# Another order of the calls on four engines, over eight batches of an audio tower

### What does this kernel compute?

```python
h = relu(conv8(x * filt) @ W_k + b_k)             # 504 tokens of 64 channels
# attention of 8 heads, rank 4
z = layernorm(layernorm(h)) * ln1_g + ln1_b
xm = z @ Wx + bx
q, k, v = softmax(xm @ Wq, -1), softmax(xm @ Wk, tokens), xm @ Wv
fx = (q @ (k.T @ v)) @ Wo + bo + layernorm(h)
z2 = layernorm(fx) * ln2_g + ln2_b
h = h + fx + gelu(z2 @ W1 + b1) @ W2 + b2         # hidden width 256
# eight experts, width 128, the best two per token by the router
z3 = layernorm(layernorm(h)) * gamma + beta
w = softmax of the top 2 of (z3 @ Wr + br), spread over 8
h = h + sum_e w[e] * (gelu(z3 @ W1[e] + b1[e]) @ W2[e] + b2[e])
```

### What was edited?

The order of the calls is another on GpSimd, ScalarE, VectorE and TensorE. The functions, their waits, the buffers and SyncE's list of loads and stores are the same, and every call of before is still made once. The lists are long; the diff is cut to the start of each, where the set-up of the weights is mixed with the first batches, and to a part of TensorE's list that the text speaks of, and to its end.

```diff
@@ gpsimd @@
-            a_rstd(0); a_rstd(1); bet_weights(); residual(0); mlp_weights(); a_rstd(2); router_weights()
-            residual(1); b_rstd(0); fx_plus_h1(0); a_rstd(3); residual(2); fx_plus_h1(1); b_rstd(1)
-            expert_weights(); m_rstd(0); a_rstd(4); residual(3); b_rstd(2); fx_plus_h1(2); residual(4); m_rstd(1)
+            a_rstd(0); a_rstd(1); residual(0); bet_weights(); mlp_weights(); a_rstd(2); fx_plus_h1(0); residual(1)
+            b_rstd(0); a_rstd(3); router_weights(); expert_weights(); b_rstd(1); residual(2); m_rstd(0); a_rstd(4)
+            residual(3); fx_plus_h1(1); b_rstd(2); fx_plus_h1(2); a_rstd(5); residual(4); m_rstd(1); sum_first(0)
...
@@ scalar @@
-            x_high(0); copy_late_taps(0); mlp_weights(); x_high(1); tokens(0); z_high(0); copy_late_taps(1)
-            x_high(2); copy_zT(0); tokens(1); x_high(3); key_query_logits(0); key_exp(0); copy_late_taps(2)
-            z_high(1); query_exp(0); x_high(4); tokens(2); router_weights(); expert_weights(); copy_qT(0)
+            x_high(0); x_high(1); copy_late_taps(0); tokens(0); mlp_weights(); x_high(2); z_high(0)
+            copy_late_taps(1); x_high(3); copy_zT(0); tokens(1); key_query_logits(0); key_exp(0); copy_late_taps(2)
+            router_weights(); query_exp(0); tokens(2); expert_weights(); z_high(1); x_high(4); copy_qT(0)
...
@@ vector @@
-            conv_weights(); x_low(0); gained_bias(); windows(0); logit_weights(); logit_bias_row(); x_low(1)
-            a_stats(0); logit_bias(); a_mean_variance(0); a_center(0); bias_by_head(); value_output_weights()
-            a_normed(0); z_low(0); windows(1); value_row_weights(); x_low(2); a_stats(1); a_mean_variance(1)
+            conv_weights(); x_low(0); x_low(1); windows(0); gained_bias(); logit_weights(); a_stats(0)
+            a_mean_variance(0); a_center(0); logit_bias_row(); logit_bias(); bias_by_head(); a_normed(0)
+            value_output_weights(); z_low(0); x_low(2); windows(1); x_low(3); value_row_weights(); a_stats(1)
...
@@ tensor @@
-            conv_high(0); conv_low(0); bias_gain(); logit_weights(); logit_bias_row(); turn_tokens(0); logit_bias()
-            value_output_weights(); conv_high(1); conv_low(1); value_row_weights(); turn_z(0); turn_tokens(1)
-            key_query_logits(0); conv_high(2); turn_queries(0); conv_low(2); turn_keys(0); value_row_bias()
+            conv_high(0); conv_low(0); bias_gain(); logit_weights(); turn_tokens(0); logit_bias_row(); conv_high(1)
+            logit_bias(); value_output_weights(); conv_low(1); turn_z(0); value_row_weights(); turn_tokens(1)
+            key_query_logits(0); conv_high(2); conv_low(2); turn_queries(0); turn_keys(0); value_row_bias()
             key_sums(0); turn_tokens(2); mlp_bias(); turn_key_sums(0); conv_high(3); value_rows(0)
-            turn_query_parts(0); conv_low(3); turn_z(1); attend(0); key_query_logits(1); turn_tokens(3)
-            turn_queries(1); conv_high(4); turn_keys(1); conv_low(4); key_sums(1); turn_z2(0); expert_bias()
-            turn_key_sums(1); mlp_hidden(0, 0); turn_query_parts(1); value_rows(1); turn_tokens(4); mlp_hidden(0, 1)
-            turn_z(2); attend(1); mlp_out(0); key_query_logits(2); turn_mlp(0); router_bias(); conv_high(5)
-            conv_low(5); turn_queries(2); turn_keys(2); key_sums(2); turn_z2(1); turn_key_sums(2); turn_z3(0)
-            value_rows(2); mlp_hidden(1, 0); route(0); hidden(0, 0); hidden(0, 1); turn_query_parts(2)
-            mlp_hidden(1, 1); hidden(0, 2); outputs(0, 0); attend(2); turn_z(3); mlp_out(1); hidden(0, 3)
-            turn_tokens(5); hidden(0, 4); turn_mlp(1); key_query_logits(3); conv_high(6); turn_gates(0)
+            turn_query_parts(0); conv_low(3); attend(0); turn_z(1); expert_bias(); key_query_logits(1)
+            turn_tokens(3); turn_queries(1); conv_high(4); turn_keys(1); conv_low(4); turn_z2(0); key_sums(1)
+            router_bias(); turn_key_sums(1); turn_query_parts(1); mlp_hidden(0, 0); value_rows(1); turn_tokens(4)
+            mlp_hidden(0, 1); turn_z(2); attend(1); mlp_out(0); key_query_logits(2); turn_mlp(0); conv_high(5)
+            turn_queries(2); turn_keys(2); key_sums(2); conv_low(5); turn_key_sums(2); turn_z2(1); turn_z3(0)
+            value_rows(2); turn_tokens(5); hidden(0, 0); mlp_hidden(1, 0); route(0); turn_query_parts(2)
+            hidden(0, 1); mlp_hidden(1, 1); hidden(0, 2); attend(2); turn_z(3); hidden(0, 3); hidden(0, 4)
...
-            spread_gates(6, 2); outputs(6, 3); spread_gates(6, 3); hidden(7, 0); route(7); hidden(7, 1)
-            hidden(7, 2); turn_result(6); hidden(7, 3); hidden(7, 4); turn_gates(7); outputs(7, 0)
+            spread_gates(6, 1); outputs(6, 2); spread_gates(6, 2); turn_z3(7); outputs(6, 3); spread_gates(6, 3)
+            hidden(7, 0); route(7); hidden(7, 1); hidden(7, 2); hidden(7, 3); turn_result(6); hidden(7, 4)
...
```

More of the change, by code:

```diff
@@ L445, in sum_rest @@
                 pool.tensor_tensor(at(sum_all, b)[:], at(sum0, b)[:], at(sum1, b)[:], ALU.add).then_inc(S["sum_all"], 1)
-            a_rstd(0); a_rstd(1); bet_weights(); residual(0); mlp_weights(); a_rstd(2); router_weights()
-            residual(1); b_rstd(0); fx_plus_h1(0); a_rstd(3); residual(2); fx_plus_h1(1); b_rstd(1)
-            expert_weights(); m_rstd(0); a_rstd(4); residual(3); b_rstd(2); fx_plus_h1(2); residual(4); m_rstd(1)
[L450 to L454, removed]
+            a_rstd(0); a_rstd(1); residual(0); bet_weights(); mlp_weights(); a_rstd(2); fx_plus_h1(0); residual(1)
+            b_rstd(0); a_rstd(3); router_weights(); expert_weights(); b_rstd(1); residual(2); m_rstd(0); a_rstd(4)
+            residual(3); fx_plus_h1(1); b_rstd(2); fx_plus_h1(2); a_rstd(5); residual(4); m_rstd(1); sum_first(0)
+            sum_rest(0); b_rstd(3); fx_plus_h1(3); m_rstd(2); a_rstd(6); sum_first(1); sum_rest(1); residual(5)
+            m_rstd(3); b_rstd(4); sum_first(2); residual(6); sum_rest(2); a_rstd(7); fx_plus_h1(4); m_rstd(4)
+            sum_first(3); residual(7); fx_plus_h1(5); sum_rest(3); b_rstd(5); b_rstd(6); sum_first(4); fx_plus_h1(6)
+            m_rstd(5); sum_rest(4); fx_plus_h1(7); b_rstd(7); m_rstd(6); sum_first(5); sum_rest(5); m_rstd(7)
+            sum_first(6); sum_rest(6); sum_first(7); sum_rest(7)
         @block.scalar
@@ L603, in _ @@
[L603 to L632, removed]
@@ L633, in _ @@
-            outputs(7, 1); hidden(7, 6); hidden(7, 7); outputs(7, 2); outputs(7, 3)
+            x_high(0); x_high(1); copy_late_taps(0); tokens(0); mlp_weights(); x_high(2); z_high(0)
+            copy_late_taps(1); x_high(3); copy_zT(0); tokens(1); key_query_logits(0); key_exp(0); copy_late_taps(2)
+            router_weights(); query_exp(0); tokens(2); expert_weights(); z_high(1); x_high(4); copy_qT(0)
+            copy_late_taps(3); copy_zT(1); x_high(5); key_query_logits(1); tokens(3); key_exp(1); z_high(2)
@@ new lines, in _ @@
+            query_exp(1); z2_high(0); copy_late_taps(4); x_high(6); copy_z2T(0); mlp_hidden(0, 0); copy_qT(1)
+            tokens(4); mlp_hidden(0, 1); copy_zT(2); mlp_out(0); key_query_logits(2); key_exp(2); z_high(3)
+            z2_high(1); query_exp(2); z3_high(0); copy_late_taps(5); x_high(7); copy_z3T(0); copy_z2T(1)
+            mlp_hidden(1, 0); hidden(0, 0); copy_qT(2); hidden(0, 1); hidden(0, 2); gate_tanh(0); copy_zT(3)
+            mlp_hidden(1, 1); key_query_logits(3); hidden(0, 3); hidden(0, 4); tokens(5); mlp_out(1); outputs(0, 0)
@@ new lines, in _ @@
+            hidden(0, 5); z2_high(2); copy_wT(0); query_exp(3); key_exp(3); outputs(0, 1); copy_z2T(2); hidden(0, 6)
+            z3_high(1); outputs(0, 2); hidden(0, 7); mlp_hidden(2, 0); z_high(4); copy_late_taps(6); outputs(0, 3)
+            copy_qT(3); copy_z3T(1); hidden(1, 0); hidden(1, 1); mlp_hidden(2, 1); hidden(1, 2); copy_zT(4)
+            gate_tanh(1); mlp_out(2); hidden(1, 3); tokens(6); key_query_logits(4); outputs(1, 0); hidden(1, 4)
+            hidden(1, 5); copy_wT(1); outputs(1, 1); z_high(5); z2_high(3); hidden(1, 6); hidden(1, 7); z3_high(2)
@@ new lines, in _ @@
+            query_exp(4); key_exp(4); outputs(1, 2); copy_z2T(3); copy_z3T(2); copy_late_taps(7); outputs(1, 3)
+            hidden(2, 0); mlp_hidden(3, 0); copy_qT(4); hidden(2, 1); mlp_hidden(3, 1); gate_tanh(2); tokens(7)
+            mlp_out(3); hidden(2, 2); outputs(2, 0); copy_zT(5); hidden(2, 3); hidden(2, 4); copy_wT(2)
+            outputs(2, 1); hidden(2, 5); hidden(2, 6); key_query_logits(5); z3_high(3); hidden(2, 7); z2_high(4)
+            outputs(2, 2); copy_z3T(3); key_exp(5); copy_z2T(4); outputs(2, 3); query_exp(5); hidden(3, 0)
@@ new lines, in _ @@
+            hidden(3, 1); mlp_hidden(4, 0); hidden(3, 2); gate_tanh(3); mlp_hidden(4, 1); mlp_out(4); z_high(6)
+            hidden(3, 3); outputs(3, 0); hidden(3, 4); copy_qT(5); copy_wT(3); hidden(3, 5); outputs(3, 1)
+            hidden(3, 6); copy_zT(6); z3_high(4); hidden(3, 7); outputs(3, 2); key_query_logits(6); copy_z3T(4)
```

(91 more changed lines are left out.)

97 lines of the change are left out of this document (40 added, 57 removed).

### Where does the old version spend its time?

The page is one execution under the profiler, slowest core; times in us unless marked ns, Lnnn a source line. Parts: engine busy times, 40 slices in busy tenths (PEclk is TensorE's granted clock), DMA queues, the critical chain, the costliest instruction groups (busy, mean ns, idle before and its releaser), DMA issues.

```text
span 226.1 us, 3966 instructions
## 1 busy us (share of the span) xinstructions
PE 204.1 (90%) x1122; PEld 127.6 (56%) x1122; DVE 153.3 (68%) x705; ACT 152.0 (67%) x270; POOL 91.9 (41%) x99
## 2 busy tenths in 40 slices
PE   0699999899989999999999999989989999998941
PEld 0486777587667566565665474656556545536411
DVE  1345668864888587899398778978696885756221
ACT  1240548554575898789887987895996797874720
POOL 8403074560715414714661563441455156124041
PEclk9985799785785999999999999997999999997995
DMA  5447120000000000010001001001000100100101
GB/s 117 111 130 168 41 84 1 3 1 0 0 4 0 1 0 0 4 23 1 0 4 23 0 3 23 1 1 26 0 1 0 23 3 0 26 0 3 23 0 23
DMA packets 13525, 4.95 MB, mean 22 GB/s; under 512 B 11264, under 2 KB 12480, under 8 KB 13504
## 3 DMA queue, kind: packets, MB, share of 16 engines
q1 hardware_dynamic: 12560, 4.63, 8.9%
q10 hardware_dynamic: 944, 0.07, 0.3%
HBM read 3.67 MB, written 1.03 MB: 21 GB/s over the span
## 4 chain that ended last, share of the span: by engine, by line
PE 85%; DVE 5%; ACT 3%; issue 2%; ACTq 2%; POOL 2%; POOLq 1%; DVEq 0%
PE bank L1280 13%; PE bank L1120 13%; PE bank L1121 9%; PE bank L1162 5%; PE bank L1163 4%; PE bank L1167 4%; PE bank L1211 4%; PE bank L1286 4%; PE bank L1115 4%; PE bank L1292 2%; PE bank L1236 2%; PE bank L1217 2%; PE bank L1250 2%; PE bank L1224 2%; DVE yg L879 2%
## 5 line engine op out<-in xcount | busy, mean ns | idle before, releaser
L579 ACT ACTIVATE eg<-bank,eb 128x504 f32<-128x504 f32 x64 | 42.4, 676 | 11.0 <-PE bank L1121 10.7
L1280 PE MATMUL bank<-eg,ew 128*64 128x504 f32 x128 | 34.2, 613 | 0.4 <-ACT y_ev L597 0.4
L879 DVE TENSOR_TENSOR yg<-y_ev,bank 128x504 f32<-128x504 f32 x32 | 21.6, 675 | 16.1 <-ACT y_ev L597 9.1
L1120 PE MATMUL bank<-z3T,ew_hi 128*128 128x504 f32 x64 | 30.4, 476 | 0.0
L410 POOL TENSOR_TENSOR a_rs<-a_var,minus_half 126x8 f32<-126x8 f32 x8 | 14.7, 1841 | 35.3 <-DVE a_var L960 35.3
L1121 PE MATMUL bank<-z3T,ew_lo 128*128 128x504 f32 x64 | 26.4, 413 | 0.0
L597 ACT ACTIVATE y_ev<-bank,eb 128x504 f32<-128x504 f32 x32 | 21.7, 678 | 7.0 <-PE bank L1280 6.5
L1162 PE MATMUL bank<-x_hi,wc_hi 128*128 128x508 f32 x32 | 16.1, 503 | 7.8 <-DVE x_lo L732 7.8
L399 POOL TENSOR_TENSOR b_rs<-b_var,minus_half 126x4 f32<-126x4 f32 x8 | 9.0, 1122 | 28.4 <-DVE b_var L897 28.4
L437 POOL TENSOR_TENSOR sum<-yg 128x504 f32<-128x504 f32 x8 | 10.3, 1284 | 19.9 <-DVE yg L879 10.6
L1120 PEld LDWEIGHTS bank<-z3T,ew_hi 128*128 128x128 f32 x64 | 13.0, 203 | 9.3 <-issue 6.4
(11 more groups left out here) (192 smaller groups left out, 497.1 us busy)
## 6 DMA issues: line engine op xcount, KB each, us to landing
x_sb<-in_x SPq DMA_DIRECT2D x8, 256.0 KB, 3.1
out<-o_sb SPq DMA_DIRECT2D x8, 126.0 KB
ew_raw<-in_L_ffn_W SPq DMA_DIRECT2D x2, 256.0 KB, 3.7
wk_sb<-in_L_tok_W_k SPq DMA_DIRECT2D x1, 256.0 KB, 3.5
ew<-in_L_ffn_W SPq DMA_DIRECT2D x1, 256.0 KB, 3.2
wxT<-in_L_attn_Wx SPq DMA_DIRECT2D x2, 64.0 KB, 3.1
w_raw<-in_L_attn_W SPq DMA_DIRECT2D x2, 64.0 KB, 3.0
g_col<-in_L_attn_ln_g SPq DMA_DIRECT2D x4, 0.2 KB, 2.8
```

Of the source, the lines that this page charges most:

```text
L579: act.activation(eg[e % 4][:], cols(BH[e % 2]), ACT.Gelu, bias=eb1[:, e:e + 1]).then_inc(gelu[e], 1)
L879: dve.tensor_tensor(yg[j][:], y_ev[j % 2][:], cols(BW), ALU.mult).then_inc(gated[j], 1)
L1120: pe.matmul(dst, w_hi, data, start=True, stop=False)
L1280: ins = pe.matmul(BY[s * C:(s + 1) * C, 0:NT], ew2[:, 2 * j + s, :], eg[(2 * j + s) % 4][:], start=True, stop=True)
```

### How fast was the old version?

| what | value |
|---|---|
| median of 3 runs | 226.0 us |
| profiled execution | 227.8 us, span 226.1 us |
| mean granted TensorE clock | 0.904 |
| TensorE busy | 204.1 us (90%) |
| VectorE busy | 153.3 us (68%) |
| ScalarE busy | 152.0 us (67%) |
| GpSimd busy | 91.9 us (41%) |
| chain that ended last, TensorE's share | 85% |

### What was predicted before the run?

TensorE was taken to bound the kernel. From 226.0 us, 3 us came off (1 us idle time, 2 us clock) and 1.5 us was added for new waits: 224.5 us, range 220.5 to 228.5.

### Faster or slower?

New time over old: 0.9627, so faster.

The new order takes 218.97 us (four runs, 216.44 to 222.2) against 226.62 us: ratio 0.9627, 95% interval 0.9525 to 0.9729, so 3.7% faster (3.4%, or 7.7 us, by the medians). Run again later, the same program took 217.0 us (six runs, 213.24 to 220.22), ratio 0.9551 (0.9423 to 0.9679). The old order's times lie between 223.0 and 228.0 us. Both orders spread widely, and the profiled execution of the old one (227.8 us) is near the top of its range, which has to be kept in mind when the first two traces are compared.

The account below looks back on a forecast made before the run.

Parts of the forecast that it names:

- 1 us less idle time: TensorE's waits between the first matmul and the last product, some 6 us idle in all: 1 us less.
- 2 us from the clock: TensorE's granted clock, 0.73 and 0.87 from 45.2 to 90.4 us, withholding 9 us: 2 us won back.
- 1.5 us for new waits: New waits caused by the new order, above all in the first 70 us: 1.5 us given back.
- its list of what a new order can win: With TensorE's matmuls unchanged, only three things: waits between matmuls, the wait at the end and the granted clock.
- TensorE bounds the kernel.: Whole kernel: TensorE is the bound, busy 204.1 of 226.1 us.
- TensorE has hardly an idle moment in the middle of the span: From 67.8 to 90.4 us TensorE is busy 22.60 of 22.60 us.
- two dips with a wait ahead of them: TensorE idle 0.94 and 0.97 us, at 39.5 to 45.2 and 62.0 to 67.8 us, ahead of the reduced clock.
- The bias products as filling: Weight-only expert_bias and router_bias go behind turn_z(1), ahead of turn_key_sums(1), where TensorE waited; no size of their own.
- x_high(1) and x_low(1) moved into idle time: Both go where ScalarE and VectorE idled; x_low(1) stood at 16.05 us before batch 0's statistics; no size of their own.
- The strongest way to the other side: b_rstd(0) and z_high(1) queued later: TensorE gaps of about 1 us, half clock after each, 229 us; slower by over 1%: 0.24.

### Why was the prediction right in its direction and too small?

The prediction was 224.5 us, between 220.5 and 228.5: 1 us less idle time and 2 us from the clock, less 1.5 us for new waits. Measured were 218.97 us. The step that failed is its list of what a new order can win: waits, the wait at the end and the clock, and nothing else. It left out that TensorE can do the same matmuls at the same clock in less time, which was worth 3.1 us and more, and it priced the clock at 2 us where it gave back 3.3 to 4.5.

The measured gain of 7.7 us by the medians (9.1 us between the two traces) has two causes, and both come from the order.

**1. At the same full clock TensorE does the same work in 3.1 us less, behind about 80 us. This is shown.** Two kernels with different orders ran through this part without any fall of the clock: one with the old order there (it had the new order until 47 us), one with the new order (it had one convolution call back in its old place, before 80 us). Work is counted here by weighing every matmul by its mean time at full clock and without a wait, 174.6 us in all. From 60 to 160 us of it the first kernel took 109.9 us and the second 106.8:

```profile
85.90:195.80 109.90, 107.30 (x619) 1.00 0.04 8
```

```profile
77.30:184.10 106.80, 105.36 (x619) 1.00 0.04 9
```

Both lines have 619 matmuls and a clock of 1.00. All other traces agree, each by the same 100 us of work:

| order behind 80 us | us at half clock in that part | us taken (to 0.2 us) |
|---|---|---|
| old, two traces | 0 | 109.9, 109.7 |
| old, two traces | 3.4 | 111.2, 111.0 |
| old, one trace | 6.8 | 112.8 |
| new, one trace | 0 | 106.8 |
| new, four traces | 3.4 | 107.7, 107.7, 108.1, 108.2 |
| new, one trace | 6.8 | 109.0 |

The first 20 us of that work (from 60 to 80) took 20.8 us in four kernels of five with the old order there, 21.2 in the fifth, which changed over from new to old shortly before, and 20.2 to 20.3 us in all six with the new, whatever the first 80 us had been. Idle time makes up 1.2 us of the difference (109.90 - 107.30 = 2.60 against 106.80 - 105.36 = 1.44 us idle). The waits of the old order are

```profile
PE bank L1184 <- DVE yg L877: 0.8, 1, 0.8
PE bank L1220 <- DVE EkT L780: 0.5, 1, 0.5
PE bank L1176 <- ACT kq L515: 0.4, 1, 0.4
PE bank L1116 <- ACT mg L586: 0.2, 1, 0.2
PE bank L1225 <- DVE Gd L789: 0.2, 1, 0.2
```

and those of the new one

```profile
PE bank L1220 <- DVE EkT L780: 0.6, 2, 0.4
PE bank L1246 <- DVE M L811: 0.2, 1, 0.2
PE bank L1276 <- DVE o_sb L985: 0.2, 1, 0.2
PE bank L1184 <- DVE yg L877: 0.2, 1, 0.2
```

So the router's products wait 0.2 us instead of 0.8 for VectorE's last gating of the batch before, and the transposes of the queries no longer 0.4 us for ScalarE. Both waits stand in all five traces with the old order in this part (0.8 and 0.4 us), and in none of the six with the new one is either over 0.2 us. The other 2 us are inside time recorded as busy, in intervals between matmuls that differ by some 0.15 us and less, which does not show as idle behind modelled ends. They can be summed but not put down to single calls, so what makes them is open.

**2. TensorE spends less time at half clock. That the order has a part in it is shown by the runs as a group, which calls do it is not.** Every run has its granted clock on record, so the time at half clock is known without a trace: 50 runs of the old order had 32.8 to 43.4 us of it, 37.4 on the mean, and ten of the new one 14.0 to 37.9, 27.5 on the mean. By the traces most of the difference lies in the first 80 us. Time at half clock before 80 us, by trace:

| order of the calls from 47 to 80 us | us at half clock, each trace | mean |
|---|---|---|
| old (five traces) | 20.5, 20.5, 27.3, 30.7, 34.1 | 26.6 |
| new (six traces) | 6.8, 13.7, 17.1, 17.1, 17.1, 20.5 | 15.4 |

The kernels of a row share the order of the calls that start between 47 and 80 us; ahead of it and behind it some have the other order. From 60 us on, still before 80, it was 3.4 to 10.2 us in each of the old, 0 in four of the new and 3.4 in the other two. One microsecond at half clock costs about 0.4 us: a line through the ten spans of the new order (211.4 us with 14.0 us of it to 220.4 us with 37.9) rises by 0.33 us for each, one through the 50 of the old order by 0.40, and two kernels with the same first 76 calls of TensorE differed by 0.45 for each.

The mean span of all these runs fell by 7.8 us, from 223.8 to 216.0. At 0.33 to 0.40 the 9.9 us less at half clock are worth 3.3 to 4.0 us of that (the 11.2 us between the traces 3.7 to 4.5), and 3.8 to 4.5 us are left that the clock does not explain: the 3.1 us of pace behind 80 us, and about 1 us more. That last microsecond is an estimate, and seems to lie in the start: with the time at half clock taken out at 0.42, the traces with the old order from 47 to 80 us reach 60 us of work at 74.3 to 75.6 us and those with the new one at 72.6 to 74.5.

Point by point:

- *"TensorE bounds the kernel."* Right, and the end didn't move: the wait for the last sum is 3.9 us before and after.
- *TensorE has hardly an idle moment in the middle of the span, so apart from waits only the clock can be won.* This is the step that failed first. A window with 22.60 of 22.60 us busy reads as full, but the new order started 137 matmuls in that window where the old one started 121. Part of that is the clock, and part may be that the window holds other calls; behind 80 us, at a clock of 1.00 in both, the same work still shrank from 109.9 to 106.8 us. The term was not in the sum at all.
- *1 us less idle time.* Right: span less busy time went from 22.0 to 21.0 us.
- *2 us back from the clock.* That the clock gives something back was right, the size was not, and the calls named for it are not shown to do it. By all runs it was 9.9 us less at half clock, worth 3.3 to 4.0 us, and by kind of trace 11.2 us, worth up to 4.5; the two traces differ by 13.6 us before 80 us, but the one of before is among the old order's worst. I had looked at two dips with a wait ahead of them and priced these; the longest stretch, 10.2 us from 49.6 us on, had no recorded wait ahead of it.
- *The bias products as filling.* Wrong in its value. With both put back to their old places the new order took 215.05 us, and with both moved ahead the old order took 225.11, a ratio of 0.998. In the old order the early place brought 5 us less at half clock by ten runs, and no time; in the new one the late place had the less, 21 us in four runs against 27.5 in ten. So their place alone does not decide the time at half clock. They do fill the wait at 39.5 us, and then miss where they stood: the new order has three waits between 51 and 59 us, 1.1 us together, that it lacks with them put back. This is most of the 1.5 us that I had set down for new waits.
- *x_high(1) and x_low(1) moved into idle time.* It did move, from 16.05 to 10.23 us, and the lead at 20 us of work was 1.4 us, but in that trace with 3.4 us less at half clock, which explains it.
- *The strongest way to the other side*, gaps of 1 us that each bring a stretch at half clock. New gaps did come, at 51.5, 54.4 and 58.2 us, with one of 0.7 us at 58.9, none over 0.8 us, and in the two traces of the new order the fall behind them came once and once not.
- The range ended at 220.5 us, for an effect of under 2.5%. The times of one and the same order span 5 us (old) and 9 us (new) here, and the three runs of before that I had (225.53 to 227.25) did not show it.

The Trainium skill, "TensorE: Matmul & The Clock Gate", section "What's actually happening", says that the gate's observation runs freely and doesn't start with the kernel, so that the same kernel warms up at different times in different runs. By that rule the traces agree in part: the same 76 calls had their first fall at 15.5 us in one kernel and at 14.4 in the other, and the unchanged new order had seven and five falls ahead of its last wait. But the first four of these came at the same times in both, to 0.1 us. The same page of the Trainium skill, section "Why this matters for your kernels", names idle gaps between bursts of matmuls as what drops the clock in mid-kernel. Here the clock fell without such a gap just ahead: in the trace of before for 10.2 us from 49.6 us on, at the end of the eight one-column products of the expert bias, with TensorE recorded busy from 41.5 us on. In no kernel was there a wait of over 1.5 us between the first matmul and the last sum.

What stays open: which of the calls before 80 us keep the clock up. The early bias products have the shorter stretch behind them (3.4 us in four traces of five, where the late ones have 6.8 or 10.2), but with them moved alone neither order's time changed in the way that this would give. Moving one convolution call behind or ahead of the thin products of batch 2 did not change the times either (226.74 us in the old order, 214.99 in the new), and its effect on the clock rests on one trace each.

### What carries over to other kernels?

A window in which the bounding engine is recorded as busy throughout is not proof that it is at its pace: count its instructions in it, or weigh them, and compare with the best stretch of the same work. Where TensorE's clock falls in mid-kernel, compare orders by several traces and by the microseconds at half clock, since one trace of an order can differ from the next by more than the change is worth; what is left at equal clock is the part that a trace can prove. Where every run has its mean granted clock on record, use all of them. A filler call moved into a wait leaves the place where it stood, and that place may have needed it as much.
